# Order of GpSimd's queue in the expert blocks: root, gather of sums, put of results and then the gather of rows

## The chip, the cores and the metric

The kernel runs on one core of a Trainium2 chip. The metric is the time that the device needs for one execution, in microseconds (us).

## The reference, cut to what matters

The input is x, 16 x 1024 rows of 256 numbers. A linear attention layer with a layer norm gives x1; then follow an expert layer (8 experts, 2 per row, a capacity for each) and a second layer norm:

```python
x = _layernorm(x + _L0_attn_ref(x, Wq, Wk, Wv, Wo, bo), axis=-1)
# expert layer, T = 16384 rows
logits = x @ wr.T
vals, idx = jax.lax.top_k(logits, 2)
...
xg = x_pad[dispatch]                                   # rows of each expert, gathered
h = _gelu(jnp.einsum('ecd,edf->ecf', xg, w1) + b1[:, None, :])
y = jnp.einsum('ecf,efd->ecd', h, w2) + b2[:, None, :]
wy = y * g[..., None]
out = jax.ops.segment_sum(wy.reshape(-1, D), dispatch.reshape(-1), num_segments=T + 1)[:T]
...
x = _layernorm(x + out, axis=-1)
```

Here D is 256 and F, the hidden width, is 1024.

## The kernel before, in words

The first quarter of the time goes to attention, routing and the first four blocks of 256 rows. The rest is the expert part (from L1320): 125 blocks of 256 rows, expert after expert, each block with the weights of its expert in SBUF as a high and a low part. TensorE computes per block 48 matmuls up (L1752, 256 to 1024 columns) and 48 down (L1768). ScalarE does the gelu (L1556) and the high part of h (L1559), VectorE the low part h_lo (L1683), on which each quarter of the down product waits.

Every engine has its own list of work, in the order of the program; semaphores connect them. For block n they do this:

- GpSimd (L1427) issues all DMAs that go by an index. `gather(n + 2)` (L1437) fetches the rows of the block after next from DRAM into `rows`, with two DMAs of 128 rows. `root(n)` (L1446) takes the inverse root of the variance. `take_up_sums(n)` (L1450) fetches what the rows' other expert has already put into the output, into `base`, again two DMAs. `put(n)` (L1460) writes the finished rows to the output, two DMAs; it waits until y is there and until TensorE has done the first quarter of block n's down product (`h_used`). The first block of each expert has its own order (`first_body`), because its sums may be those of the block just put.
- SyncE (L1417) runs, in this order in each turn of its loop: `load_base(n)` (L1406), which waits for block n's sums on VectorE; the store of the gathered rows n+2 to a staging area in DRAM (L1394), which waits for the landing of `gather(n + 2)`; `load_x4(n + 2)` (L1401), four DMAs that bring these rows back in the form that VectorE transposes, and which wait for the landing of that store and for VectorE's transposition of block n+1.
- VectorE (L1667) begins its block with `pick(n + 2)` (L1594), which copies the indices that `gather(n + 2)` reads. Then come the sums of the block finished before (`add_up`, L1616), the indices of the next base, the statistics (`spread`, with the variance at L1634), h_lo of the first quarter, `factors` (L1640), which waits for `root`, the result y (`finish_rows`, L1649), h_lo of the other quarters, the transposition of the rows of block n+1 (L1602) and its low part, and last the sum of y and the bias (L1708), which waits for the end of TensorE's down product. In the second block of an expert the sums stand after the second h_lo. Four blocks of each expert but the last also split the next expert's weights.

The wait in `pick` counts the landed gathers; in block n it holds until `gather(n + 1)` has landed:

```python
def pick(n):
    dve.wait_ge(gathered, 16 * BT * (n - 1))
    V.tensor_copy(pick_idx[:, :], column(n + 1, 0)).then_inc(pick_ready, 1)
```

ScalarE loads the weights of the expert after next in the fifth block of an expert.

Of the kernel before, what the change touches and what calls it, by code (L numbers as in the profile page):

```python
# [6 lines left out]
def build(nc, x, x_t, wq, wk, wv_t, wo, wo_t, bo, bo_t, wr_t, w1, b1_t, w2, b2, out):  # L7
# [48 lines left out]
    with outer:  # L56
# [8 lines left out]
        def wait_apart(eng, which, value):  # L65


            eng.wait_ge(which, value)
            eng.sem_inc(apart, 1)
# [1250 lines left out]
        with ExitStack() as phase:  # L1320
# [107 lines left out]
            def _(pool):  # L1428
# [8 lines left out]
                def gather(n):  # L1437

                    pool.wait_ge(stored, 16 * (n - 1))
                    wait_apart(pool, pick_ready, n - 1)  # L1440
                    for t in range(BT):
                        pool.indirect_dma_start(  # L1442
                            out=rows[:, t, :], out_offset=None, in_=x1_dram,
                            in_offset=bass.IndirectOffsetOnAxis(ap=pick_idx[:, t:t + 1], axis=0)).then_inc(gathered, 16)

                def root(n):  # L1446
                    pool.wait_ge(var_done, n + 1)
                    G.tensor_tensor(rstd[:, :], rstd[:, :], minus_half[:, :], ALU.pow).then_inc(root_done, 1)  # L1448

                def take_up_sums(n):  # L1450

                    pool.wait_ge(base_done, 16 * (n + 1))
                    wait_apart(pool, base_ready, n + 1)
                    for t in range(BT):
                        pool.indirect_dma_start(  # L1455
                            out=base[:, t, :], out_offset=None, in_=out_dram,
                            in_offset=bass.IndirectOffsetOnAxis(ap=base_idx[:, t:t + 1], axis=0),
                            bounds_check=T - 1, oob_is_err=False).then_inc(base_loaded, 16)

                def put(n, unit=None):  # L1460
                    wait_apart(pool, y_done, n + 1)
                    if unit is not None:

                        wait_apart(pool, h_used, n * UNITS + unit)
                    for t in range(BT):
                        pool.indirect_dma_start(  # L1466
                            out=out_dram, out_offset=bass.IndirectOffsetOnAxis(ap=put_idx[:, t:t + 1], axis=0),
                            in_=y[:, t, :], in_offset=None,
                            bounds_check=T - 1, oob_is_err=False).then_inc(put_done, 16)
# [16 lines left out]
                def lay_table(e):  # L1486

                    before = pool.value_load(plan[0:1, E + e:E + e + 1], min_val=5 * e, max_val=e * BLOCKS)
                    cols = EC + 2 * BT if e == E - 1 else EC
                    G.tensor_copy(table[:, bass.ds(before * BT + BT, cols), :],  # L1490
                                  table_in[:, e * EC:e * EC + cols, :]).then_inc(table_padded, 1)
                    pool.wait_ge(table_padded, 4 + e)
# [2 lines left out]

                def first_body(n, lays=()):

                    gather(n + 2)
                    root(n)
                    put(n)  # L1500
                    for e in lays:
                        lay_table(e)
                    pool.wait_ge(put_done, 16 * BT * (n + 1) + 16)
                    take_up_sums(n)

                def body(n, lays=(None, None)):
                    gather(n + 2)
                    root(n)
                    take_up_sums(n)
                    if lays[0] is not None:  # L1510
                        lay_table(lays[0])
                    put(n, 1)
                    if lays[1] is not None:
                        lay_table(lays[1])

                def expert(e):
                    blocks, before = blocks_of(pool, e)
                    first_body(before)
                    with pool.Fori(1, blocks) as block:
                        body(before + block)  # L1520


                first_body(0, (1, 2))
                body(1, (3, 4))
                body(2, (5, 6))
                body(3, (7, None))
                blocks, _ = blocks_of(pool, 0)
# [285 lines left out]
```

## Time and profile before

| | us |
|---|---|
| median of 3 runs | 2128.8 (2124.38 to 2133.09) |
| the profiled execution | 2125.91 |
| its span in the profile | 2124.2 |
| TensorE busy | 1990.9 (94%) |
| VectorE busy | 1519.7 (72%) |
| GpSimd busy | 1252.9 (59%) |
| ScalarE busy | 1125.9 (53%) |

The span is the time from the first to the last instruction of the profiled execution. Matmuls are pipelined, so busy time of TensorE is not time at its peak; what counts is where it waits. PE is TensorE, DVE VectorE, ACT ScalarE, POOL GpSimd and SP SyncE; a q behind a name is the engine's queue, which issues DMAs.

### The profile page before, as it was taken

The numbers are of one execution on the slowest core, as the hardware profiler recorded it, in microseconds if no ns is written. First come the engines' busy times: TensorE is split into PE (matmuls) and PEld (weight loads), VectorE is DVE, ScalarE is ACT, GpSimd is POOL, SyncE is SP. The second block draws the span as 40 slices with busy tenths as digits, with TensorE's granted clock in tenths as the row PEclk, the third lists the DMA queues.
The fourth block names the chain that finished last, engine by engine and source line by source line (L and its number), as shares of the span: only waits on it lengthen the run. The fifth ranks groups of instructions, "written<-read, shape, count | busy, mean of one in ns | idle before, by whom it ended". The sixth has DMA issues, their size and how long they took to land.

```text
span 2124.2 us, 53012 instructions
## 1 busy us (share of the span) xinstructions
PE 1990.9 (94%) x15708; PEld 1914.7 (90%) x15709; DVE 1519.7 (72%) x4485; ACT 1125.9 (53%) x2519; POOL 1252.9 (59%) x1323
## 2 busy tenths in 40 slices
PE   7999999998878999999999999999999999998996
PEld 6988888887878999999999999999999989998996
DVE  3777877878657686777668677777777686766775
ACT  3566666666634554545445454545445545554453
POOL 1277767777755555655555555555556555655564
PEclk9999999999989999999999999999999999999998
DMA  5244344333154344335434544454454444444443
GB/s 187 85 136 149 116 136 147 115 126 119 52 173 137 109 123 142 117 107 156 120 103 124 154 117 122 119 164 122 122 158 132 127 123 131 137 132 120 135 140 100
DMA packets 306950, 272.74 MB, mean 128 GB/s; under 512 B 167331, under 2 KB 276094, under 8 KB 305744
## 3 DMA queue, kind: packets, MB, share of 16 engines
q1 hardware_dynamic: 253264, 171.59, 27.1%
q0 software_dynamic: 45200, 84.85, 12.7%
q10 hardware_dynamic: 8432, 15.73, 2.2%
q14 instruction: 39, 0.32, 0.1%
q8 instruction: 15, 0.25, 0.0%
HBM read 186.58 MB, written 102.26 MB: 136 GB/s over the span
## 4 chain that ended last, share of the span: by engine, by line
PE 24%; issue 19%; POOL 18%; DVE 8%; DMA 5%; DVEq 2%; ACT 0%; POOLq 0%; ACTq 0%; SPq 0%
PE y_ps L1768 19%; POOL rows L1442 9%; PE h_ps L1752 4%; DVE h_lo L1683 4%; POOL rstd_b L1448 4%; POOL out L1466 3%; DMA stage<-rows 2%; POOL slot_table L467 2%; DMA rows<-x_rows,pick_idx 1%; DVE rstd_b L1640 1%; DVE rstd_b L1642 1%; DVE y L1649 1%; DVE put_idx L1647 1%; DMA stage<-rows_second 0%; DVEq L1647 0%
## 5 line engine op out<-in xcount | busy, mean ns | idle before, releaser
L1556 ACT ACTIVATE h_ps<-h_ps,b_sb 128x256 f32<-128x256 f32 x1000 | 406.3, 444 | 539.3 <-PE h_ps L1752 534.1
L1768 PE MATMUL y_ps<-w_hi,h_hi 128*128 128x256 f32 x2000 | 574.5, 287 | 72.8 <-DVE h_lo L1683 72.0
L1768 PE MATMUL y_ps<-w_hi,h_lo 128*128 128x256 f32 x2000 | 559.6, 280 | 0.0
L1752 PE MATMUL h_ps<-bt_hi,w_hi 128*128 128x256 f32 x2000 | 556.1, 278 | 3.6 <-issue 2.1
L1768 PE MATMUL y_ps<-w_lo,h_hi 128*128 128x256 f32 x2000 | 559.5, 280 | 0.0
L1752 PE MATMUL h_ps<-bt_hi,w_lo 128*128 128x256 f32 x2000 | 555.0, 277 | 0.0
L1752 PE MATMUL h_ps<-bt_lo,w_hi 128*128 128x256 f32 x2000 | 554.9, 277 | 0.0
L1768 PEld LDWEIGHTS y_ps<-w_hi,h_hi 128*128 128x128 f32 x2000 | 379.4, 190 | 98.6 <-DVE h_lo L1683 98.4
L1442 POOL DMA_INDIRECT rows<-x_rows,pick_idx x250 | 247.3, 989 | 333.0 <-issue 280.0
L1752 PEld LDWEIGHTS h_ps<-bt_hi,w_hi 128*128 128x128 f32 x2000 | 377.1, 189 | 5.4 <-issue 3.5
L1768 PEld LDWEIGHTS y_ps<-w_lo,h_hi 128*128 128x128 f32 x2000 | 379.2, 190 | 0.0
L1768 PEld LDWEIGHTS y_ps<-w_hi,h_lo 128*128 128x128 f32 x2000 | 378.7, 189 | 0.0
L1752 PEld LDWEIGHTS h_ps<-bt_lo,w_hi 128*128 128x128 f32 x2000 | 376.2, 188 | 0.0
L1752 PEld LDWEIGHTS h_ps<-bt_hi,w_lo 128*128 128x128 f32 x2000 | 376.1, 188 | 0.0
L1455 POOL DMA_INDIRECT base<-out,base_idx x250 | 263.9, 1055 | 185.5 <-DMA base<-stage 109.7
L467 POOL DMA_INDIRECT slot_table<-entry,where x256 | 283.1, 1106 | 130.9 <-issue 59.8
L1683 DVE TENSOR_TENSOR h_lo<-h_ps,h_hi 128x512 fp32r<-128x512 f32 x500 | 329.0, 677 | 14.7 <-ACT h_hi L1559 14.7
L1466 POOL DMA_INDIRECT out<-y,put_idx x252 | 255.9, 1016 | 103.2 <-issue 66.0
L1559 ACT ACTIVATE h_hi<-h_ps 128x512 fp32r<-128x512 f32 x500 | 299.6, 599 | 15.8
L1708 DVE TENSOR_TENSOR y_raw<-y_ps,b_sb 128x512 f32<-128x512 f32 x125 | 86.3, 691 | 176.2 <-PE y_ps L1768 176.2
L1543 ACT ACTIVATE bt_hi<-tb_ps 128x512 fp32r<-128x512 f32 x126 | 75.5, 600 | 199.1 <-DVE tb_ps L1602 185.5
L1616 DVE SCALAR_TENSOR_TENSOR y_raw<-y_raw,gate,base 128x256 f32<-128x256 f32 x252 | 111.0, 482 | 20.6 <-DMA base<-out,base_idx 15.1
(281 smaller groups left out, 3425.7 us busy)
## 6 DMA issues: line engine op xcount, KB each, us to landing
stage<-rows SPq DMA_DIRECT2D x126, 256.0 KB, 2.8
x<-stage SPq DMA_DIRECT2D x504, 64.0 KB
base<-stage SPq DMA_DIRECT2D x125, 256.0 KB, 2.8
xt_raw<-in_x_t SPq DMA_DIRECT2D x32, 512.0 KB
x_raw<-in_x SPq DMA_DIRECT2D x64, 256.0 KB, 3.3
x_rows<-x_sb SPq DMA_DIRECT2D x32, 512.0 KB
out<-alone SPq DMA_DIRECT2D x32, 512.0 KB, 4.5
w_raw<-in_w ACTq DMA_DIRECT2D x14, 1024.0 KB, 8.9
```

The source lines that it names most:

```text
L467: pool.indirect_dma_start(out=table_dram, out_offset=bass.IndirectOffsetOnAxis(ap=where[u][:, c, t:t + 1], axis=0), in_=entry[u][:, c, t, ...
L1442: pool.indirect_dma_start(out=rows[:, t, :], out_offset=None, in_=x1_dram, in_offset=bass.IndirectOffsetOnAxis(ap=pick_idx[:, t:t + 1], ax ...
L1448: G.tensor_tensor(rstd[:, :], rstd[:, :], minus_half[:, :], ALU.pow).then_inc(root_done, 1)
L1455: pool.indirect_dma_start(out=base[:, t, :], out_offset=None, in_=out_dram, in_offset=bass.IndirectOffsetOnAxis(ap=base_idx[:, t:t + 1], a ...
L1466: pool.indirect_dma_start(out=out_dram, out_offset=bass.IndirectOffsetOnAxis(ap=put_idx[:, t:t + 1], axis=0), in_=y[:, t, :], in_offset=No ...
L1556: nc.scalar.activation(half, half, ACT.Gelu_apprx_tanh, bias=b1_sb[:, bass.ds(e * FT + 2 * g + i, 1)]).then_inc(gelu_done, 1)
L1559: nc.scalar.activation(h_hi[:, g, :], h_ps[:, g, :], ACT.Copy).then_inc(h_hi_done, 1)
L1616: ins = V.scalar_tensor_tensor(y_raw[:, t, :], y_raw[:, t, :], gate[:, t, 0:1], base[:, t, :], ALU.mult, ALU.add)
L1683: V.tensor_tensor(h_lo[:, g, :], h_ps[:, g, :], h_hi[:, g, :].bitcast(F), ALU.subtract).then_inc(h_lo_done, 1)
L1708: V.tensor_tensor(y_raw[:, :, :], y_ps[:, :, :], b2_sb[:, bass.ds(e * D, D)].rearrange("p (a d) -> p a d", a=1).broadcast_to([P, BT, D]), ...
L1752: ins = nc.tensor.matmul(h_ps[:, g, (f % 2) * BLK:(f % 2 + 1) * BLK], w[:, c:c + P], v[:, k, :], start=(i == 0), stop=(i == 3 * DK - 1))
L1768: ins = nc.tensor.matmul(y_ps[:, t, :], v[:, g, h:h + P], w[:, c:c + D], start=(f == 0 and t == 0 and part == 0), stop=(f == FT - 1 and t ...
```

## The change

`gather(n + 2)` moves from the first place of GpSimd's block to the place behind `put`. In the first block of an expert it moves behind `put` too, and stays ahead of the gather of sums.

```diff
                 def first_body(n, lays=()):
 
-                    gather(n + 2)
                     root(n)
                     put(n)
+                    gather(n + 2)
                     for e in lays:
                         lay_table(e)
                     pool.wait_ge(put_done, 16 * BT * (n + 1) + 16)
                     take_up_sums(n)
 
                 def body(n, lays=(None, None)):
-                    gather(n + 2)
                     root(n)
                     take_up_sums(n)
                     if lays[0] is not None:
                         lay_table(lays[0])
                     put(n, 1)
+                    gather(n + 2)
                     if lays[1] is not None:
                         lay_table(lays[1])
```

## Rows read from the trace of the kernel before

**Rows 1.** The page's busy times, shares of the span and instruction counts.

```profile
PE 1990.9 (94%) x15708; PEld 1914.7 (90%) x15709; DVE 1519.7 (72%) x4485; ACT 1125.9 (53%) x2519; POOL 1252.9 (59%) x1323
```

**Rows 2.** Who waited for whom from 520 us on: total, times, longest.

```profile
PE y_ps L1768 <- DVE h_lo L1683: 72.0, 109, 6.7
...
SPq L1401 <- DMA stage<-rows: 49.8, 26, 6.6
```

**Rows 3.** Timeline of VectorE, one ordinary block: start, duration, instruction, idle before.

```profile
1411.40 0.17 DVE L1597 COPY pick_idx<-table 128x2 int32 x1
1411.60 0.88 DVE L1616 SCALAR_TENSOR_TENSOR y_raw<-y_raw,gate,base 128x256 f32<-128x256 f32 x2
...
1413.70 0.23 DVE L1634 TENSOR_SCALAR rstd_b<-mean_var_b 128x2 f32<-128x2 f32 x1
...
1415.50 0.16 DVE L1640 TENSOR_TENSOR rstd_b<-rstd_b,gate 128x2 f32<-128x2 f32 x1 [0.90 <-POOL rstd_b L1448]
...
1416.30 0.73 DVE L1649 TENSOR_SCALAR y<-y_raw,mean_b,rstd_b 128x256 f32<-128x256 f32 x2
1416.94 1.28 DVE L1683 TENSOR_TENSOR h_lo<-h_ps,h_hi 128x512 fp32r<-128x512 f32 x2
...
1422.99 0.17 DVE L1597 COPY pick_idx<-table 128x2 int32 x1
```

**Rows 4.** Timeline of GpSimd over the same block, with the put before it.

```profile
1411.10 1.00 POOL L1466 DMA_INDIRECT out<-y,put_idx  x1 [0.31 <-issue]
1412.43 1.00 POOL L1442 DMA_INDIRECT rows<-x_rows,pick_idx  x1 [0.34 <-issue]
1413.74 0.97 POOL L1442 DMA_INDIRECT rows<-x_rows,pick_idx  x1 [0.30 <-issue]
1414.73 0.73 POOL L1448 TENSOR_TENSOR rstd_b<-rstd_b,minus_half_b 128x2 f32<-128x2 f32 x1
1416.30 1.07 POOL L1455 DMA_INDIRECT base<-out,base_idx  x1 [0.83 <-issue]
1417.68 1.01 POOL L1455 DMA_INDIRECT base<-out,base_idx  x1 [0.30 <-PE y_ps L1768]
1419.00 1.02 POOL L1466 DMA_INDIRECT out<-y,put_idx  x1 [0.30 <-issue]
1420.33 0.99 POOL L1466 DMA_INDIRECT out<-y,put_idx  x1 [0.31 <-issue]
```

**Rows 5.** Timeline of SyncE's queue over the same block.

```profile
1412.69 0.39 SPq L1406 DMA_DIRECT2D base<-stage  x1
1416.81 0.41 SPq L1394 DMA_DIRECT2D stage<-rows  x1
```

**Rows 6.** SyncE and GpSimd one block earlier, where load_base follows x4 directly.

```profile
1399.97 1.91 SPq L1401 DMA_DIRECT2D x<-stage  x4
1402.66 0.38 SPq L1406 DMA_DIRECT2D base<-stage  x1
1405.96 0.41 SPq L1394 DMA_DIRECT2D stage<-rows  x1
1408.16 1.91 SPq L1401 DMA_DIRECT2D x<-stage  x4
...
1407.07 1.08 POOL L1455 DMA_INDIRECT base<-out,base_idx  x1 [3.20 <-DMA base<-stage]
```

**Rows 7.** The add of y by line: count, min/median/max ns, first and last start.

```profile
L1708 DVE TENSOR_TENSOR y_raw<-y_ps,b_sb x125: 683/692/693, 626.0 to 2107.2; 128x512 f32<-128x512 f32 x125
```

**Rows 8.** Windows: length; busy us by engine; granted clock, DMA share, GB/s.

```profile
648.00:650.00 2.00, 1.40 (x6) 1.40 (x7) 2.00 (x4) 0.19 (x1) 1.20 (x2) 0.50 0.40 132
...
656.00:658.00 2.00, 2.00 (x20) 2.00 (x20) 1.98 (x6) 0.53 (x2) 0.24 (x1) 1.00 0.00 0
```

**Rows 9.** Timeline of VectorE and GpSimd at the end of the kernel.

```profile
2112.21 0.73 DVE L1649 TENSOR_SCALAR y<-y_raw,mean_b,rstd_b 128x256 f32<-128x256 f32 x2
...
2110.68 0.72 POOL L1448 TENSOR_TENSOR rstd_b<-rstd_b,minus_half_b 128x2 f32<-128x2 f32 x1 [4.20 <-DVE rstd_b L1634]
...
2113.84 1.03 POOL L1466 DMA_INDIRECT out<-y,put_idx  x1 [2.44 <-DVE y L1649]
```

## The prediction

> **What bounds the kernel now.** I read the page first, then who waited for whom, then one ordinary block of the expert part engine by engine. TensorE is busy 94% of the span [rows 1]; in the expert part its one repeated wait is for h_lo, 72.0 us over 109 waits, 0.66 us each [rows 2]. The timeline of VectorE shows where that comes from [rows 3]: in the block whose `pick` starts at 1411.40 the variance is ready at 1413.93, but `factors` (L1640) starts only at 1415.50, after 0.90 us idle for GpSimd's `root`; y and the second h_lo stand behind it. GpSimd's timeline says why [rows 4]: the second gather of rows ends at 1414.71, and `root` starts at 1414.73, 0.8 us after its input was ready. So the block is TensorE's, with some half microsecond given away because two gathers stand ahead of `root`. The block takes 11.59 us, from `pick` at 1411.40 to the next at 1422.99 [rows 3]; GpSimd itself is not full.
>
> **The change, part by part.** No instruction is added or removed; eight expert-start blocks and 117 ordinary ones get another order on GpSimd's queue.
>
> *Root first.* It can start about 0.1 us after the variance instead of 0.8 us; `factors`, y and h_lo follow 0.7 us sooner. This alone would take most of TensorE's 72 us [rows 2], if nothing else became late.
>
> *Gather of rows last.* In the ordinary block the gather of block n+2 now waits for root(n), the two gathers of sums and the two puts. The puts of the shown block end at 1421.32 [rows 4]. Gathers right behind puts exist in the trace: a put starts at 1411.10, the gathers at 1412.43 and 1413.74 (0.34 us after the put's end, 2.28 us for both), and SyncE's store of these rows, which waits for their landing, starts at 1416.81, 2.10 us after the second gather's end [rows 4, 5]. So the moved gather would start at 1421.66 and land at 1426.04. In the present kernel that block's gather landed at 1416.81.
>
> Who waits for it? Three waits, read in the code. (1) `pick(n+2)`, the first step of VectorE's block n, waits until gather(n+1) has landed, because it overwrites the indices which that gather reads. Now that gather stands at the end of GpSimd's block n-1: its landing at 1426.04 is 3.05 us after the time at which the next `pick` starts, 1422.99 [rows 3]. Behind `pick` on VectorE's queue are the sums, the variance and every h_lo of the block, so TensorE waits too. The cover is gone in the very first ordinary block. (2) SyncE's store of the rows, behind which stand load_x4 and, in the next turn of its loop, `load_base`. (3) GpSimd's own gathers of sums, which wait for the base that `load_base` brings.
>
> (2) and (3) close a loop, and so the lateness isn't 3 us once but a new period. From the landing of gather(n+1) to that of gather(n+2):
> - store of the rows until load_x4 may start: 2.20 us (1405.96 to 1408.16, the store being what load_x4 waited for) [rows 6];
> - four x4 loads and the loop's turn until `load_base` is issued: 2.69 us (1399.97 to 1402.66) [rows 6]. Its other wait, the sum of block n, is long over: `pick` to the end of the sums is 1.08 us [rows 3];
> - `load_base` until the gather of sums starts: 4.41 us where it goes out right behind x4 (1402.66 to 1407.07) [rows 6], 3.61 us where the x4 loads had long been done (1412.69 to 1416.30) [rows 4, 5]. In the new loop it always goes right behind x4, so I take 4.3, nearer to the first;
> - two gathers of sums 2.39, a gap of 0.31, two puts 2.32 (1416.30 to 1421.32) [rows 4]. The put also waits for y and for TensorE's first quarter of the down product; y is there 5.63 us after `pick` in the shown block (1411.40 to 1417.03) [rows 3], the down product about as early, and the put's turn comes 11.9 us after the landing;
> - a gap of 0.34, two gathers of rows 2.28, landing 2.10 [rows 4, 5].
>
> Sum: 2.20 + 2.69 + 4.3 + 2.39 + 0.31 + 2.32 + 0.34 + 2.28 + 2.10 = 18.9 us for an ordinary block, against 11.59. GpSimd's `root` and all of VectorE's and TensorE's work lie beside this. The gain of the earlier root is then worth nothing: TensorE idles for 18.9 less some 11 us anyway.
>
> The Trainium skill (DMA: Bandwidth & Descriptors, section "Anatomy of one DMA", SWDGE path) gives about 2.0 us fixed plus bytes/436 GB/s for a DMA that GpSimd issues. For a gather of 128 KB that is 2.3 us instead of the 2.10 us, an estimate that would add 0.2 us a block, some 23 us in all.
>
> *Expert-start blocks.* There the order becomes root, put, gather of rows, and then the gather of sums, so the loop is shorter: landing, `pick` to the end of y 5.63 us (1411.40 to 1417.03) less the 0.7 us of the earlier root [rows 3]; 0.90 us from y to the put (2112.94 to 2113.84) [rows 9]; then 2.32 + 0.34 + 2.28 + 2.10. Sum: 12.9 us. The gather of sums behind it ends within the next block's first 3 us, while the next `load_base` is still behind store and x4.
>
> *Weight loads.* They come once for each of six experts in the middle of the loop; SyncE's longest wait for a stored block is 6.6 us there [rows 2], 4.4 more than 2.2. In the loop nothing covers that any more: 6 x 4.4 = 26 us, bounded below by nothing (if the load falls into the middle of GpSimd's descriptors).
>
> *End.* `root` of the last block stands behind the last gather of rows now: from the landing, the sum above reaches the gather's end at 16.8 us, and the variance is there at about 15.4, so 1.5 us; the way from this root to the end, 13.5 us, stays [rows 9].
>
> *Total.* The adds of y run from 626.0 to 2107.2 [rows 7]: 124 periods, 1481.2 us. After: 117 x 18.9 + 7 x 12.9 = 2301.6, which is 820 us more; with 26 and 1.5, 848 us. The profiled execution took 2125.9 us (span 2124.2 and 1.7 around it), 0.1% below the median of the three runs, so the sum stands for the median as well: 2974, which I round to 2970 us.
>
> **The rivals.**
> *A shorter loop.* If `load_base` were held up only by the sums and not by SyncE's store and x4, the loop would be `pick` to `load_base` 1.29 us (1411.40 to 1412.69) [rows 3, 5], then 3.61 and the rest of the list: 14.7 us. 117 x 14.7 + 7 x 12.9 - 1481 + 26 gives 355 us more: 2480 us. For it: base takes 3.61 us when alone. Against it: SyncE runs its list in order, and the x4 loads stand ahead of `load_base` in every turn.
>
> *The gather stays hidden* (the other side: faster). The mechanism is the earlier root with a gather that still lands before `pick`; the place is the 3.05 us by which it misses in the shown block, and it decides as soon as base comes 3.1 us earlier than shown. Then most of the 72 us goes, some 55: 2070 us. Against it: gather of sums waits for base already now, and nothing in the change brings base 3 us forward; the root does not feed it.
>
> *TensorE at half its clock.* With 7 us of idle in each period the clock falls: after an idle stretch ending at 648.6 the granted clock was 0.50 (1.2 GHz) over 648 to 650 and 1.00 again (2.4 GHz) at 656 to 658 [rows 8]. If it stayed at half for the whole block, the 10.9 us of TensorE (11.59 less 0.66) would be 21.9 and set the period: 124 x 21.9 - 1481 = 1235 us more, 3360 us. Against it: it comes back within 8 us of work [rows 8], and the extra 3 to 4 us fit into the 7 us of idle. The Trainium skill (TensorE: Matmul & The Clock Gate, Part 1) states that the low clock is the default and that activity releases it; by that rule part of every block would run at 1.2 GHz, and this rival is the rule's far end.
>
> *That the change does not do what it says* is excluded by the diff: the calls are moved in both functions.
>
> **How the numbers follow.** Chances: forecast 0.87, shorter loop 0.05, half clock 0.04, hidden gather 0.04. The range takes the forecast's unknowns: base at 3.6 us (-82), no weight-load term (-26): 2860; contention of 0.4 us a block (+47) and expert-start blocks as long as ordinary ones (+42): 3060. I give 2855 to 3060; the rivals lie outside. About 0.5% is what a measurement can tell from no change: faster 0.04, within it 0.01, slower 0.95.
>
> **What would show it.** In the profile after: `pick` idle for the landing of a gather in nearly every block, some 7 us each counted from the y add; `pick` to `pick` 18.9 us; gather of sums idle for base by several us; load_x4 waiting for its store in every turn; TensorE near 60% busy with a lower mean clock; `root` starting 0.1 us after the variance. If the period is 14.7, SyncE's order was not in the loop; if it is 22, the clock was; if `pick` never waits, the base came sooner than I think.

## The result and the profile after

The changed kernel takes 2883.8 us (median of ten runs) against 2126.1 us for the kernel before in the same rounds: a ratio of 1.356, with a 95% interval of 1.355 to 1.358. The forecast was 2970 us within 2855 to 3060.

The page of the changed kernel: span and busy times, and two lines of the chain that ended last.

```profile
span 2877.7 us, 53133 instructions
...
PE 2221.2 (77%) x15708; PEld 2141.8 (74%) x15709; DVE 1518.7 (53%) x4485; ACT 1127.5 (39%) x2519; POOL 1245.4 (43%) x1323
...
DMA 30%; issue 22%; POOL 14%; SPq 6%; PE 5%; DVE 2%; POOLq 2%; ACT 0%; DVEq 0%; ACTq 0%
DMA rows<-x_rows,pick_idx 12%; DMA base<-stage 10%; DMA stage<-rows 8%; SPq L1401 5%; POOL out L1466 5%; PE y_ps L1768 4%; POOL rows L1442 4%; POOL base L1455 3%; POOL slot_table L467 1%; DVE y_raw L1616 1%; DVE h_lo L1683 0%; PE h_ps L1752 0%; SPq L1417 0%; DVE stats_b L1627 0%; POOLq L1519 0%
```

The engines' instruction counts are those of [rows 1], and VectorE and GpSimd are busy for almost the same time. But TensorE has 5% of the chain, whose largest piece is DMAs: the rows' landing, the base's, the store's. Those are the links of the loop that the forecast drew.

Who waited for whom from 600 us on in the changed kernel: total, times, longest.

```profile
PE y_ps L1768 <- DVE h_lo L1683: 595.2, 132, 9.6
...
DVE pick_idx L1597 <- DMA rows<-x_rows,pick_idx: 761.0, 122, 11.0
...
DVE rstd_b L1640 <- POOL rstd_b L1448: 22.5, 117, 1.6
...
POOL base L1455 <- DMA base<-stage: 579.4, 115, 6.7
...
SPq L1401 <- DMA stage<-rows: 187.9, 125, 3.2
```

The earlier root does what it should: VectorE waits 0.19 us for it, 22.5 us over 117 waits. But TensorE's wait for h_lo grew from 72.0 us [rows 2] to 595.2, and load_x4 now waits for its store in every block, 125 times instead of 26.

One ordinary block of the changed kernel, SyncE's queue, then GpSimd, then VectorE: start, duration, instruction.

```profile
1806.82 0.41 SPq L1394 DMA_DIRECT2D stage<-rows  x1
1809.01 1.91 SPq L1401 DMA_DIRECT2D x<-stage  x4
1811.72 0.39 SPq L1406 DMA_DIRECT2D base<-stage  x1
1824.93 0.41 SPq L1394 DMA_DIRECT2D stage<-rows  x1
...
1809.37 0.72 POOL L1448 TENSOR_TENSOR rstd_b<-rstd_b,minus_half_b 128x2 f32<-128x2 f32 x1 [4.47 <-DVE rstd_b L1634]
1815.40 1.09 POOL L1455 DMA_INDIRECT base<-out,base_idx  x1 [5.31 <-DMA base<-stage]
1816.79 1.00 POOL L1455 DMA_INDIRECT base<-out,base_idx  x1 [0.30 <-issue]
1818.09 1.02 POOL L1466 DMA_INDIRECT out<-y,put_idx  x1 [0.30 <-issue]
1819.42 1.00 POOL L1466 DMA_INDIRECT out<-y,put_idx  x1 [0.31 <-issue]
1820.72 0.99 POOL L1442 DMA_INDIRECT rows<-x_rows,pick_idx  x1 [0.30 <-issue]
1822.02 0.98 POOL L1442 DMA_INDIRECT rows<-x_rows,pick_idx  x1 [0.30 <-issue]
...
1806.81 0.17 DVE L1597 COPY pick_idx<-table 128x2 int32 x1 [6.80 <-DMA rows<-x_rows,pick_idx]
...
1809.11 0.17 DVE L1634 TENSOR_SCALAR rstd_b<-mean_var_b 128x2 f32<-128x2 f32 x1
...
1810.12 0.16 DVE L1640 TENSOR_TENSOR rstd_b<-rstd_b,gate 128x2 f32<-128x2 f32 x1 [0.18 <-POOL rstd_b L1448]
```

The loop can be read off line by line: store 1806.82, x4 1809.01 (2.19 us), load_base 1811.72 (2.71), gather of sums 1815.40 (3.68), its end 1817.79 (2.39), puts 1818.09 to 1820.42 (0.30 and 2.33), gather of rows 1820.72 to 1823.00 (0.30 and 2.28), next store 1824.93 (landing 1.93). Sum: 18.11 us. The median distance of two stores over the expert part is 18.1 us, in the kernel before it was 11.65.

### The profile page after: what moved, and what is told of

Its sections match the earlier page's. It is cut to its first block, busy times and chain, and to the rows that moved or that the text cites. A ratio compares the mean times of both kernels' runs of the same rounds, so it can differ in the third digit from the quotient of the medians.

```text
span 2877.7 us, 53133 instructions
## 1 busy us (share of the span) xinstructions
PE 2221.2 (77%) x15708; PEld 2141.8 (74%) x15709; DVE 1518.7 (53%) x4485; ACT 1127.5 (39%) x2519; POOL 1245.4 (43%) x1323
## 4 chain that ended last, share of the span: by engine, by line
DMA 30%; issue 22%; POOL 14%; SPq 6%; PE 5%; DVE 2%; POOLq 2%; ACT 0%; DVEq 0%; ACTq 0%
DMA rows<-x_rows,pick_idx 12%; DMA base<-stage 10%; DMA stage<-rows 8%; SPq L1401 5%; POOL out L1466 5%; PE y_ps L1768 4%; POOL rows L1442 4%; POOL base L1455 3%; POOL slot_table L467 1%; DVE y_raw L1616 1%; DVE h_lo L1683 0%; PE h_ps L1752 0%; SPq L1417 0%; DVE stats_b L1627 0%; POOLq L1519 0%
## 5 line engine op out<-in xcount | busy, mean ns | idle before, releaser
L1768 PE MATMUL y_ps<-w_hi,h_hi 128*128 128x256 f32 x2000 | 686.0, 343 | 595.6 <-DVE h_lo L1683 595.2
L1768 PEld LDWEIGHTS y_ps<-w_hi,h_hi 128*128 128x128 f32 x2000 | 486.1, 243 | 626.1 <-DVE h_lo L1683 625.5
L1768 PE MATMUL y_ps<-w_hi,h_lo 128*128 128x256 f32 x2000 | 659.8, 330 | 0.0
L1768 PE MATMUL y_ps<-w_lo,h_hi 128*128 128x256 f32 x2000 | 656.2, 328 | 0.0
L1768 PEld LDWEIGHTS y_ps<-w_hi,h_lo 128*128 128x128 f32 x2000 | 487.3, 244 | 0.0
L1768 PEld LDWEIGHTS y_ps<-w_lo,h_hi 128*128 128x128 f32 x2000 | 482.9, 241 | 0.0
L1597 DVE COPY pick_idx<-table 128x2 int32 x125 | 21.2, 169 | 763.0 <-DMA rows<-x_rows,pick_idx 761.0
L1448 POOL TENSOR_TENSOR rstd_b<-rstd_b,minus_half_b 128x2 f32<-128x2 f32 x126 | 90.9, 722 | 586.9 <-DVE rstd_b L1634 586.9
```

The costliest lines, as they stand in the source:

```text
L1768: ins = nc.tensor.matmul(y_ps[:, t, :], v[:, g, h:h + P], w[:, c:c + D], start=(f == 0 and t == 0 and part == 0), stop=(f == FT - 1 and t ...
```

## The experiments

Where no interval is given, a run has one time.

**Root alone.** Does the gather of rows cost anything when it goes behind the root, but not behind the base?

```diff
                     root(n)
+                    gather(n + 2)
                     take_up_sums(n)
...
                     put(n, 1)
-                    gather(n + 2)
```

In the first block of an expert likewise: root, gather, put.

> Only the root goes ahead of the gather of rows: root, gather of rows, gather of sums, put (and in an expert's first block root, gather of rows, put, gather of sums). Loop theory: the gather of rows starts some 1.9 us later than in the kernel before and still lands some 9 us before the next pick, so no loop closes; the earlier root takes most of TensorE's 72 us of waiting for h_lo: 2060 to 2090 us, faster than the kernel before. Rival (any lateness of the gather is paid in each block): 1.9 us x 117, about 2350 us.

Measured: 2068.7 us, 0.9735 of the kernel before (0.9719 to 0.9752). This beats both kernels. Its timeline in one block, GpSimd, SyncE's store of the gathered rows and VectorE's next `pick`:

```profile
1814.70 0.71 POOL L1448 TENSOR_TENSOR rstd_b<-rstd_b,minus_half_b 128x2 f32<-128x2 f32 x1 [2.45 <-DVE rstd_b L1634]
1815.62 1.01 POOL L1442 DMA_INDIRECT rows<-x_rows,pick_idx  x1 [0.20 <-issue]
1816.94 0.98 POOL L1442 DMA_INDIRECT rows<-x_rows,pick_idx  x1 [0.30 <-issue]
...
1819.88 0.41 SPq L1394 DMA_DIRECT2D stage<-rows  x1
...
1823.45 0.17 DVE L1597 COPY pick_idx<-table 128x2 int32 x1
```

And TensorE's wait for h_lo in this kernel, from 600 us on, with the page's busy times:

```profile
PE y_ps L1768 <- DVE h_lo L1683: 31.9, 43, 3.1
...
PE 1973.9 (95%) x15708; PEld 1913.9 (93%) x15709; DVE 1537.4 (74%) x4485; ACT 1130.1 (55%) x2519; POOL 1243.2 (60%) x1323
```

The gather ends at 1817.92 and its store starts at 1819.88, so `pick` at 1823.45 finds it landed, with 3.6 us to spare. The expectation's 9 us were wrong from the start: even in the kernel before the gather lands only 6.2 us ahead of the next `pick` (1416.81 to 1422.99 [rows 3, 5]). Of TensorE's 72.0 us of waiting 40.1 are gone. The span is 57.1 us shorter (2067.1 for 2124.2); the other 17.0 us are busy time of TensorE, 1973.9 for 1990.9 [rows 1]. Why that shrank, no run here shows. So the gather can move by a few microseconds, not by ten.

**Gather between sums and put.**

```diff
                     take_up_sums(n)
...
-                    put(n, 1)
                     gather(n + 2)
+                    put(n, 1)
```

> In ordinary blocks the gather of rows stands between the gather of sums and the put; first blocks as in the changed kernel. Loop theory: the loop loses only the put, 2.19 + 2.70 + 3.66 + 2.39 + 0.31 + 2.28 + 1.96 = 15.5 us a block instead of 18.1, so about 2880 - 117 x 2.6 = 2580 us. Rival (each block pays only what its own pick is late): the gather lands 2.6 us sooner, the 3.05 us of lateness shrink to 0.4 us, about 2170 us.

Measured: 2595.8 us (2580 expected); the median distance of two stores is 15.59 us. The loop predicts this; a lateness that is paid once per block does not. SyncE and GpSimd in one block:

```profile
1814.33 0.41 SPq L1394 DMA_DIRECT2D stage<-rows  x1
...
1829.89 0.41 SPq L1394 DMA_DIRECT2D stage<-rows  x1
...
1823.00 1.09 POOL L1455 DMA_INDIRECT base<-out,base_idx  x1 [5.46 <-DMA base<-stage]
1825.70 0.97 POOL L1442 DMA_INDIRECT rows<-x_rows,pick_idx  x1 [0.30 <-issue]
```

**Only a wait ahead of the gather.** No DMA of GpSimd stands ahead of the gather here, only the wait for the base.

```diff
                     root(n)
+                    pool.wait_ge(base_done, 16 * (n + 1))
+                    gather(n + 2)
                     take_up_sums(n)
...
                     put(n, 1)
-                    gather(n + 2)
```

> Order as in the first experiment (root, gather of rows, gather of sums, put), but in ordinary blocks the gather of rows also waits for base_done, so no DMA of GpSimd stands ahead of it, only the wait for the base. Loop theory: the wait alone closes the loop, 2.19 + 2.70 + 3.66 + 2.28 + 1.96 = 12.8 us a block against 11.1 in the first experiment: about 2069 + 117 x 1.7 = 2270 us. Rival (what costs is GpSimd's work ahead of the gather, the two sums and the two puts): as the first experiment, about 2070 us.

Measured: 2292.2 us (2270 expected), median distance of two stores 12.92 us. Who GpSimd's gather of rows waited for, from 620 us on:

```profile
POOL rows L1442 <- DMA base<-stage: 323.0, 114, 8.5
```

Against the first experiment that is 224 us for the place of one wait; the gather of sums, the next thing on GpSimd's list, waits for the same landing anyway. So the loss doesn't need GpSimd's work ahead of the gather: it is enough that the gather depends on the base, which depends by way of SyncE on the gather before. GpSimd's work lengthens the loop where it stands in it, as the put did above.

**SyncE: base ahead of x4.** The changed kernel, with one line of SyncE's loop moved (and `load_base(0)` ahead of the loop, and a wait for the last base behind it).

```diff
                 with sp.Fori(0, total) as n:
-                    load_base(n)
                     sp.wait_ge(gathered, 16 * BT * (n + 2))
                     store_rows(n + 2, rows, stored)
+                    load_base(n + 1)
                     wait_apart(sp, xt_ready, n + 1)
                     load_x4(n + 2)
```

> The changed kernel, with SyncE issuing the next load_base right behind the store of the rows, ahead of the four x4 loads. Loop theory: of store, x4 and load_base only the time from pick to the sums (1.29 us) stays in the loop: 1.29 + 3.66 + 2.39 + 0.31 + 2.32 + 0.30 + 2.28 + 1.96 = 14.5 us a block, about 2880 - 117 x 3.6 = 2460 us. Rival (the lateness comes from GpSimd's own list and pick, not by way of SyncE): no change, 2880 us.

Measured: 2500.4 us; median distance of two stores 14.59 us. A change on SyncE alone, with GpSimd's late gather untouched, takes 3.5 us off each block. One block:

```profile
1806.95 0.41 SPq L1394 DMA_DIRECT2D stage<-rows  x1
1808.19 0.38 SPq L1406 DMA_DIRECT2D base<-stage  x1
1809.14 1.91 SPq L1401 DMA_DIRECT2D x<-stage  x4
1821.44 0.40 SPq L1394 DMA_DIRECT2D stage<-rows  x1
```

The total is 40 us above the expectation. A part of that can be seen: where the sums come late in VectorE's block, x4 stands behind them now, and the transposition waits for it (49.5 us in 16 waits).

**Pick at the end of VectorE's block.** The largest wait of a computing engine in the trace after is the 761.0 us of `pick`. Here it comes after the split of the next rows and the next gates, so that the sums, the statistics and every h_lo stand ahead of it.

```diff
-                    pick(n + 2)
                     if split and late:
...
+                    pick(n + 2)
                     dve.wait_ge(y_done, n + 1)
```

> The changed kernel, with VectorE's pick moved from the start of its block to its end, so that sums, variance and h_lo no longer stand behind the wait for the gather. Loop theory: the loop runs by way of SyncE (store, x4, load_base), so the time stays within 1% of the changed kernel, 2850 to 2910 us, and only the place of VectorE's idle time moves. Rival (the wait in pick, 761 us of idle in the profile, is what costs the time): most of it comes back, 2130 to 2250 us.

Measured: 2909.5 us, so nothing is gained. The group of `pick` in this kernel (busy us, mean ns, idle before), and then who waited for whom from 620 us on:

```profile
L1597 DVE COPY pick_idx<-table 128x2 int32 x125 | 21.4, 171 | 6.2
```

```profile
DVE tb_ps L1602 <- DMA x<-stage: 509.6, 118, 7.9
DVE y_raw L1616 <- DMA base<-out,base_idx: 269.4, 123, 5.0
...
PE y_ps L1768 <- DVE h_lo L1682: 604.6, 278, 6.8
```

The 761 us of idle time ahead of `pick` are 6.2 now, and turn up ahead of the transposition and of the sums instead. TensorE waits as long as before, and two stores are 18.16 us apart. That longest wait was a symptom.

**The loop cut in both places.** `pick` as in the last run, and SyncE issues `load_base(n + 1)` ahead of its wait for gather n+2.

```diff
                 with sp.Fori(0, total) as n:
-                    load_base(n)
+                    load_base(n + 1)
                     sp.wait_ge(gathered, 16 * BT * (n + 2))
```

> GpSimd's order as in the changed kernel, but the loop is cut in both places: pick stands at the end of VectorE's block, and SyncE issues load_base of block n+1 ahead of its wait for the landing of gather n+2. Loop theory: the gather is still as late on GpSimd's list, but what is left of the loop goes over two blocks (base, sums, put, gather, landing, store, x4, transposition, y add: about 25.7 us for two), 12.9 us a block, about 2280 us (2200 to 2330). Rival (the order on GpSimd is the cost in itself, or base or the DMAs are slower there): near the cut of SyncE alone or above, 2450 us or more.

Measured: 2557.0 us, a miss (2280 expected); two stores are 14.68 us apart. The trace shows why, on VectorE and GpSimd (lines are shifted by two):

```profile
1859.15 0.73 DVE L1604 STREAM_TRANSPOSE tb_ps<-x 128x512 f32<-128x512 f32 x1 [1.94 <-DMA x<-stage]
...
1861.58 0.17 DVE L1599 COPY pick_idx<-table 128x2 int32 x1
...
1862.60 0.99 POOL L1444 DMA_INDIRECT rows<-x_rows,pick_idx  x1 [1.64 <-issue]
```

GpSimd is through with its puts at 1860.95, and its gather starts 1.02 us after `pick` does, as in the blocks before and after. `pick` stands behind the transposition, which waits for x4, which needs the gather before: the edit made a new loop over one block. From this `pick` to the next it takes 14.30 us (1861.58 to 1875.88). So `pick` went ahead of the transposition:

```diff
                         if g == UNITS - 2:
+                            pick(n + 2)
                             turn_rows(n + 1)
...
-                    pick(n + 2)
                     dve.wait_ge(y_done, n + 1)
```

> As the run with the loop cut in both places (2557 us), but with pick in the middle of VectorE's block, directly ahead of the transposition, and not behind it. In that run GpSimd's gather of rows waited for pick, and pick stood behind the transposition, which waits for the x4 loads: a new loop over one block of transposition, pick, gather, landing, store, x4, 14.3 us. Loop theory: without it only the loop over two blocks is left, 12.9 us a block, about 2280 us (2220 to 2360). Rival (the late order costs more than its loops): it stays at 2500 us or above.

Measured: 2337.5 us (2280 expected, up to 2360); median distance of two stores 12.76 us (12.9 expected). With GpSimd's order exactly that of the changed kernel, 546 of the 758 us are gone, so this order isn't the cost by itself. What is left can't be put down to the expected loop over two blocks. One ordinary block, SyncE, GpSimd, VectorE and TensorE (the last three's lines are shifted by two here too):

```profile
1928.34 0.38 SPq L1406 DMA_DIRECT2D base<-stage  x1
1929.02 0.41 SPq L1394 DMA_DIRECT2D stage<-rows  x1
1932.02 1.90 SPq L1401 DMA_DIRECT2D x<-stage  x4
...
1941.92 0.41 SPq L1394 DMA_DIRECT2D stage<-rows  x1
...
1938.86 0.97 POOL L1444 DMA_INDIRECT rows<-x_rows,pick_idx  x1 [0.30 <-issue]
...
1927.27 0.88 DVE L1618 SCALAR_TENSOR_TENSOR y_raw<-y_raw,gate,base 128x256 f32<-128x256 f32 x2
1936.16 0.73 DVE L1604 STREAM_TRANSPOSE tb_ps<-x 128x512 f32<-128x512 f32 x1 [2.88 <-DMA x<-stage]
1939.36 0.69 DVE L1710 TENSOR_TENSOR y_raw<-y_ps,b_sb 128x512 f32<-128x512 f32 x1 [0.61 <-PE y_ps L1770]
1940.17 0.88 DVE L1618 SCALAR_TENSOR_TENSOR y_raw<-y_raw,gate,base 128x256 f32<-128x256 f32 x2
...
1937.52 0.39 PE L1770 MATMUL y_ps<-w_hi,h_hi 128*128 128x256 f32 x1 [1.16 <-DVE h_lo L1684]
```

Here another path closes on itself within one block, without a gather: sums (1927.27), `load_base`, which waits for them, the store behind it on SyncE's list, x4, the transposition, the last h_lo behind that, the last quarter of the down product, the add of y, the next sums (1940.17). That is 12.90 us. SyncE's new order made this path. In 84 of 125 blocks the store goes out 0.9 us or less after `load_base`. The gather ends at 1939.83, only 2.09 us ahead of its store at 1941.92, so the expected loop is about as long, and no run tells which of the two sets the period. Over half of what is left by the stores (124 of 220 us) stands in the 25 blocks longer than 14 us, 23 of them among the first six of an expert.

**Only the expert-start blocks.** The first blocks of the experts in the changed order, the ordinary ones as before.

```diff
                 def body(n, lays=(None, None)):
+                    gather(n + 2)
                     root(n)
                     take_up_sums(n)
...
                     put(n, 1)
-                    gather(n + 2)
```

> Only the eight expert-start blocks get the changed order; ordinary blocks as in the kernel before. Loop theory: a single late gather delays one pick by about 1.5 us and the next block, whose gather is early again, catches up: 8 x 1.5 = 12 us at most, less some 0.7 us per block from the earlier root, 2120 to 2140 us, no difference clear of 0.5%. Rival (lateness once there is carried on from block to block): 1.5 us in each of the 117 blocks, about 2300 us.

Measured: 2132.7 us, 1.0033 of the kernel before (1.0013 to 1.0052). VectorE's waits in this kernel:

```profile
DVE pick_idx L1597 <- DMA rows<-x_rows,pick_idx: 12.2, 7, 2.4
```

Seven picks wait 1.7 us each, 12.2 us in all, and the kernel takes some 7 us more. A gather that is late once is caught up in the next block; only where each block's gather depends on the one before does the delay become a period.

## Why the prediction was right, step by step

*Root first.* Right: `root` starts 0.09 us behind the variance (1809.28 to 1809.37), and `factors` waits 0.18 us instead of 0.90. The first experiment measured 2068.7 us, against the 2070 of the rival "the gather stays hidden". That agreement is in part luck: the rival's 55 us were to come out of TensorE's wait, which gave 40.1, and the other 17.0 us came out of TensorE's busy time, for which the prediction had no term. That the earlier root is worth nothing with the gather behind the put follows from the loop; no run tested it alone.

*The loop and its links.* Right, and shown three times by its length: taking the put out (15.59 us a block for 15.5), leaving only the wait (12.92 for 12.8), SyncE's other order (14.59 for 14.5). The links in these expectations were read from the changed kernel's trace, so they test which links belong to the loop, not the prediction's sizes. The cut (12.76 for 12.9) shows that most of the cost isn't GpSimd's order by itself; that its period met the expectation is in part luck, since a path that the expectation didn't have is as long. That the loop runs by way of SyncE and not by way of `pick` is shown by the pair of SyncE's order (faster) and the late `pick` (no gain).

*Its size.* 18.9 us were forecast, 18.1 measured; over 117 blocks these 0.8 us are 94 us, and the whole difference between 2974 and the profiled execution's 2879.4 us is 95; smaller misses cancel. The term that was mis-sized is the base: 4.3 us, taken from the block where `load_base` follows x4 directly [rows 6]; in the changed kernel it follows x4 directly in every ordinary block, and the base takes 3.68 us, as in the other row, 3.61 [rows 4, 5]. So x4 ahead of it was not by itself what made it 4.41. The traces narrow it down. In the kernel before, `load_base` follows x4 directly in six blocks, each some 13 us after a load of weights, and takes 4.23 to 4.41 us in all six, with the gather of rows in flight. In the changed kernel the six blocks at about the same distance from a load of weights take 3.56 to 3.70 us, x4 directly ahead, without the gather. And in the kernel before, the 86 blocks in which the gather was in flight, x4 was not directly ahead and the gather of sums waited for the base took 3.62 to 4.04 us. So neither x4 nor the gather nor the weights does it alone; the gather right behind x4 is what the six blocks have and the changed kernel has not. No run tested that alone. The landing of the gather was 1.93 us, not 2.10 and not the 2.3 of the estimate beside the sum, another 0.2 us a block.

*Expert-start blocks.* 12.9 us forecast; the stores there are 12.6 us apart.

*Weight loads.* 4.4 us each forecast; the six blocks concerned take 21.2 to 23.0 us, 3.1 to 4.9 more than an ordinary one.

*End.* Forecast 1.5 us more behind the last y add, measured 1.0: from it to the end of the span it is 18.0 us (2859.7 to 2877.7), 17.0 before.

*TensorE at half its clock.* The clock does fall, in every block from 1100 to 1250 and from 1800 to 1836 us, and it doesn't set the period. Windows of the changed kernel: length, busy us by engine, granted clock, DMA share, GB/s. Behind them, from the timeline, TensorE's first matmul of the down product.

```profile
1810.00:1812.00 2.00, 2.00 (x9) 2.00 (x10) 1.48 (x6) 0.00 (x0) 0.09 (x1) 0.50 0.56 128
...
1816.00:1818.00 2.00, 2.00 (x19) 2.00 (x18) 0.00 (x0) 0.00 (x0) 1.49 (x2) 1.00 0.13 37
```

```profile
1810.00 0.58 PE L1768 MATMUL y_ps<-w_hi,h_hi 128*128 128x256 f32 x1 [5.18 <-DVE h_lo L1683]
```

After 5.18 us of idle TensorE starts at 1.2 GHz, and in the window from 1816 us on it is back at 2.4 GHz. The down product starts 8 us ahead of the put of this block (1818.09), which had only `issue` to wait for, so the low clock holds up nothing in the loop. The sign "TensorE near 60% busy" did not come: the page says 77%. The down product's matmuls last longer (0.33 us each against 0.28 for the up product), so the busy share counts the low clock as work.

## What to carry to other kernels

When a DMA is moved behind another wait on its queue, follow its landing through every list until it comes back to the same place in the next block; if it does, add up the links: the sum is the new period, and work elsewhere no longer matters. Lateness that comes once is caught up; lateness that feeds itself is paid in every block. The longest wait in the trace is only one place on the loop, so look for the edge whose removal shortens the period, and keep the part of a change that doesn't close a loop (here the root ahead of the gather, 2.7% faster). An edit that opens one loop can close another: both cuts here did.

## What the runs showed that was not expected

In the changed kernel four x4 loads issued directly ahead of the base's load on the same queue don't delay it: 3.68 us with them, against 3.61 us without them in the kernel before. And a wait for a landing that the next step waits for anyway cost 224 us where it stood ahead of the gather.
